# Keys' fold beside the forward transform in two buffers, and VectorE's step woven anew

## The chip, the cores and the metric

The kernel runs on one core of one Trainium2 chip, as one launch. The metric is the device time of that core in microseconds. Five engines work from queues of their own: TensorE (PE), VectorE (DVE), ScalarE (ACT), GpSimd (POOL) and SyncE (SP), which issues all the transfers.

## The reference

The input x holds 64 sequences of 32 tokens with 256 features, ctx 257 context rows of 192 features for each sequence. Three residual blocks follow each other, each on a layer norm of x:

- Cross attention with a state space block. `scores = (x Wq)(ctx Wk)^T / sqrt(32)` for 4 heads; of the 257 scores of each row the 32 largest go through a softmax, the mean over the heads weighs `ctx Wv`, and the result c_t gives scales and shifts (film) ahead of and behind a long convolution over the 32 tokens (in the reference by FFT). Then `xt = x + y`, `h = gelu(norm(xt) W1 + b1) W2 + b2` with 1024 hidden units, and a norm of `xt + h`.
- Self attention over 32 tokens with one head of 256 features.
- A mixture of 8 experts with 128 hidden units each: gates are the softmax of the two largest router logits (a product and a cosine), and all experts are computed and weighed with their gates.

All is float32. The output has the shape of x.

## The kernel before, in words

Four sequences make a tile of 128 rows, 16 tiles in all. The loop `run(step)` has 18 steps, and in step n four tiles are at work: `a` = n (scores and top 32), `b` = n - 1 (head mean, film, transform, W1), `c` = n - 2 (W2 and self attention) and `dd` = n - 3 (experts); `following` is tile n + 1, which exists up to n = 14. Each engine has one `step` function, its instructions run in exactly the order written, and `wait(engine, s[name], count)` holds an engine until another has counted the semaphore up. `link(...)` makes VectorE wait for its own instruction before it goes on. `Tile.count(per, more)` is per x tile + more, None (no wait) if that isn't positive.

The keys are folded away: for each tile, `query` makes qT = Wq^T x^T on TensorE (L1089) from the transposed tokens xT, ScalarE copies it to SBUF (L634), and `keyed` (the fold) multiplies it with Wk on TensorE (L1099, L1104, on 32 rows of the array for each head) into four PSUM banks, from which ScalarE copies qk1 and qk2 (L641). `scores` (L1116) and `scores_end` (L1122, L1125) multiply qk1 and qk2 with the transposed context, two sequences at a time (q = 0, 1).

PSUM has eight banks: SS (two, the scores), BB = B0 and B1, PC = PA and C0, D0 and D1. The fold writes SS and PC.

TensorE's list in a full step: W2 of c (`down`, L1159), transposes of xl3 for dd (L1082), scores(a, 0), router (L1194), the head mean `am` of b (L1201, from prob and wsel), first half of expert layer one with am's transposes and z (L1219) between, film (L1237, L1238), transpose of the gates (L1241), scores(a, 1), forward transform (L1254), scores_end(a, 1), experts 0 and 1 (L1153), inverse transform (L1264), transposes of xl2, film out (L1271, L1272), the product qk_w (L1277), the values (L1279), experts 2 and 3, scores of the second attention (L1289), **query(following)**, experts 4 to 7, its weighted values (L1305, from pT_blk), transposes of hn, expert bias (L1151), output product (L1316), first half of W1 (L1136), **keyed(following)**, second half of W1.

VectorE's list: norm xl3; the last of the four searches for eight maxima (`find8`) and their replacement (`take8`) of b, second pair; `probs(b, 1)` (L825, L829); xt2 and its statistics (L865, L781, L782); `maxima` and `take` of a, first pair; router logits; u_c and x1 (L887 to L896) with statistics; gates (L902 to L904); xf (L913, L914); had (L924, L925), the transform's product, which reads BB and PC; maxima of the second pair; the sums `gated` over the experts (L844 to L852); yb and xt (L940 to L943) with statistics; softmax of the second attention up to pT_blk (L952 to L960); hn (L963); x2 (L970) with statistics; `probs(a, 0)`; searches of the second pair.

GpSimd's list (L571 to L612): `weights(b, 1)` (wsel, L580), xb_c, roots of norms 1 and 2 (L553 to L556), the inputs' norms of following, norm 0 of b, norm 3 of c and its length (L564 to L569), weights(a, 0), xt_b (L607), out_sb of dd (L612). ScalarE's list holds the copies out of PSUM, GELU and Exp; a load of the function's table stands ahead of each change between these two, and L702 runs a GELU of one column early. SyncE (L330 to L341) issues for each step the load of xT, after a wait for z the contexts of tile n + 1, and, when GpSimd has written out_sb, the output.

## Time and profile before

| | us |
|---|---|
| median of three runs | 601.24 (599.11 to 605.0) |
| the profiled execution, its own time | 601.02 |
| its span, first to last instruction | 599.2 |
| TensorE busy | 550.1 (92%) |
| VectorE busy | 497.5 (83%) |
| ScalarE busy | 292.6 (49%) |
| GpSimd busy | 282.3 (47%) |
| mean granted TensorE clock | 0.972 |

The own time is 1.8 us more than the span: what lies ahead of the first and behind the last instruction. Sums are made against the 601.02. The chain of work that ended last is TensorE for 77% of the span. Timelines give the start of each group of like instructions on one engine, how long the group took, its source line, and in brackets the idle time of the engine ahead of it with the instruction that ended it. TensorE carries out each float32 product as two instructions, so `x16` of L1136 are 8 products.

### The profile page before, as it was taken

What the parts mean: (1) busy time and instruction counts of PE and PEld (TensorE: products, weight loads), DVE (VectorE), ACT (ScalarE), POOL (GpSimd) and SP (SyncE); (2) the same over time, 40 slices, a digit from 0 to 9 for tenths busy, and PEclk for the clock granted to TensorE, in tenths of its full rate; (3) what the DMA queues carried; (4) which work ended last, traced back from release to release, by engine and by line L of the source; (5) the groups of instructions that cost most, each with busy time, mean ns of one, the idle gap of its engine ahead of it and who ended that gap; (6) DMA issues with size and microseconds to landing.
All of it is one profiled execution on the core that took longest, in us unless ns stands there. A gap on an engine that the chain in (4) does not pass through costs nothing.

```text
span 599.2 us, 13091 instructions
## 1 busy us (share of the span) xinstructions
PE 550.1 (92%) x4558; PEld 406.0 (68%) x4558; DVE 497.5 (83%) x1761; ACT 292.6 (49%) x768; POOL 282.3 (47%) x662
## 2 busy tenths in 40 slices
PE   2588487999999999999999999999999999989877
PEld 2344264868686877778786868686868687766755
DVE  7997877689898999989899999898999899966433
ACT  3132242364646565555546463646464656434522
POOL 7755147525445362626363636353544535251621
PEclk9998898899999999999999999999999999989988
DMA  8488203030403030301213030303030300000000
GB/s 269 76 311 340 79 1 122 2 113 2 131 2 131 1 128 4 100 33 59 73 25 108 19 113 20 112 19 114 2 131 2 131 1 10 2 10 2 9 1 18
DMA packets 17957, 42.33 MB, mean 71 GB/s; under 512 B 2770, under 2 KB 9570, under 8 KB 17380
## 3 DMA queue, kind: packets, MB, share of 16 engines
q1 hardware_dynamic: 17892, 41.51, 20.7%
q8 instruction: 36, 0.59, 0.4%
q14 instruction: 29, 0.24, 0.1%
HBM read 39.37 MB, written 2.13 MB: 69 GB/s over the span
## 4 chain that ended last, share of the span: by engine, by line
PE 77%; DVE 3%; issue 3%; POOL 3%; ACT 2%; POOLq 0%; DVEq 0%
PE D L1136 9%; PE BB L1136 9%; PE BB L1159 8%; PE D L1153 8%; PE SS L1116 4%; PE SS L1122 3%; PE PC L1277 3%; PE PC L1316 2%; PE PC L1279 2%; PE BB L1237 2%; PE BB L1238 2%; PE BB L1272 2%; PE BB L1271 2%; PE PC L1219 2%; PE BB L1254 2%
## 5 line engine op out<-in xcount | busy, mean ns | idle before, releaser
L553 POOL TENSOR_SCALAR var_in<-mv 128x1 f32<-128x1 f32 x64 | 14.0, 219 | 238.4 <-DVE mv L782 140.9
L817 DVE MATCH_REPLACE8 work<-top,work 128x257 f32<-128x257 f32 x192 | 77.5, 412 | 0.0
L1136 PE MATMUL D<-ang,e_w 128*128 128x128 f32 x512 | 73.6, 292 | 0.0
L1136 PEld LDWEIGHTS D<-ang,e_w 128*128 128x128 f32 x512 | 65.6, 202 | 10.1 <-issue 10.1
L811 DVE MAX8 top<-work 128x8 f32<-128x257 f32 x192 | 71.1, 412 | 0.0
L1153 PE MATMUL D<-expw,ang 128*128 128x256 f32 x256 | 66.0, 389 | 1.2 <-ACT ang L628 0.9
L1136 PE MATMUL BB<-ang,w 128*128 128x128 f32 x512 | 65.0, 282 | 0.9 <-ACT ang L709 0.9
L1136 PEld LDWEIGHTS BB<-ang,w 128*128 128x128 f32 x512 | 62.1, 196 | 3.1 <-ACT ang L709 1.3
L628 ACT ACTIVATE ang<-BB,cols 128x128 f32<-128x128 f32 x128 | 36.5, 367 | 50.9 <-PE BB L1136 50.9
L1159 PE MATMUL BB<-expw,ang 128*128 128x256 f32 x256 | 57.9, 379 | 0.0
L649 ACT ACTIVATE expo<-SS,nmax,srs 128x257 f32<-128x257 f32 x64 | 32.7, 562 | 51.5 <-DVE work L797 51.3
L1153 PEld LDWEIGHTS D<-expw,ang 128*128 128x128 f32 x256 | 45.7, 190 | 12.8 <-issue 4.5
L1159 PEld LDWEIGHTS BB<-expw,ang 128*128 128x128 f32 x256 | 47.4, 190 | 5.8
L850 DVE SCALAR_TENSOR_TENSOR ang<-D,gate,ang 128x256 f32<-128x256 f32 x96 | 41.7, 476 | 1.1 <-PE D L1153 1.1
L1116 PE MATMUL SS<-ctx_t,qk 128*128 128x257 f32 x128 | 35.5, 402 | 7.3 <-ACT expo L649 6.1
L555 POOL TENSOR_TENSOR rstd<-var_in,mhalf 128x1 f32<-128x1 f32 x64 | 36.3, 567 | 5.3
L649 ACT ACT_TABLE_LOAD x28 | 35.9, 1283 | 0.5
L628 ACT ACTIVATE ang<-D,cols 128x128 f32<-128x128 f32 x128 | 35.7, 355 | 0.5 <-PE D L1136 0.3
L1116 PEld LDWEIGHTS SS<-ctx_t,qk 128*128 128x128 f32 x128 | 23.3, 201 | 16.0 <-issue 13.9
L825 DVE SCALAR_TENSOR_TENSOR prob<-work,expo 128x257 f32<-128x257 f32 x64 | 32.6, 546 | 0.0
L580 POOL TENSOR_SCALAR wsel<-head,rsum_row,tm_tile 128x32 f32<-128x32 f32 x64 | 23.6, 380 | 14.5 <-issue 13.1
L790 DVE MAX8 top<-SS 128x8 f32<-128x257 f32 x64 | 23.9, 414 | 4.6 <-PE SS L1125 4.6
(262 smaller groups left out, 1238.5 us busy)
## 6 DMA issues: line engine op xcount, KB each, us to landing
ctx_n<-in_ctx_n SPq DMA_DIRECT2D x16, 768.0 KB, 4.3
ctx_t<-in_ctxT SPq DMA_DIRECT2D x16, 514.0 KB
ctx_t<-in_ctxT SPq DMA_DIRECT2D x16, 257.0 KB
xT<-in_xT SPq DMA_DIRECT2D x16, 128.0 KB, 2.5
x_all<-in_x SPq DMA_DIRECT2D x4, 512.0 KB, 9.2
out<-out_sb SPq DMA_DIRECT2D x16, 128.0 KB, 1.7
ctx_l<-in_ctx_l SPq DMA_DIRECT2D x16, 96.0 KB, 5.1
w<-in_W SPq DMA_DIRECT2D x1, 1024.0 KB
```

The lines of the kernel that those rows point to most:

```text
L555: link(tt(rstd[k][:, 0:1], w, mhalf[:, 0:1], ALU.pow))
L628: ins = A(dst[:, k, :], bank[:, 128 * (k % 4):128 * (k % 4) + 128], ACT.Gelu, bias=bias[:, k:k + 1])
L649: A(expo[:, 2 * q + k, :], S[k][:, 0:G], ACT.Exp, bias=nmax[:, 2 * q + k:2 * q + k + 1], scale=srs[:, a.n, 2 * q + k:2 * q + k + 1]).then_ ...
L790: V.max(top[:, 2 * q + k, 0:8], S[k][:, 0:G]).then_inc(chains["top"], 1)
L811: V.max(top[:, 2 * q + k, 8 * r8:8 * r8 + 8], work[:, 2 * q + k, :]).then_inc(chains["top"], 1)
L817: V.match_replace(work[:, 2 * q + k, :], top[:, 2 * q + k, 8 * r8:8 * r8 + 8], work[:, 2 * q + k, :], TAKEN).then_inc(chains["taken"], 1)
L825: V.scalar_tensor_tensor(prob[:, 2 * q + k, :], work[:, 2 * q + k, :], TAKEN, expo[:, 2 * q + k, :], ALU.is_equal, ALU.mult, accum_out=psu ...
L850: V.scalar_tensor_tensor(acc[k % 2][:, :], bank, gate[:, k:k + 1], acc[k % 2][:, :], ALU.mult, ALU.add).then_inc(s["acc_v"], 1)
L1116: MM(S[u][:, 0:G], qk1[:, 2 * q + u, :, :].rearrange("p h t -> p (h t)"), ctx_t1[a.p][:, 2 * q + u, :], start=True, stop=False)
L1136: ins = MM(bank[:, 128 * m:128 * m + 128], w[:, k, at:at + 128], xs[:, 128 * k:128 * k + 128], start=k == 0, stop=k == 1)
L1153: MM(bank, act2[:, k, :], e_w2[:, k, :], start=True, stop=True).then_inc(s["eo_mm"], 1)
L1159: ins = MM(B1[:, 0:D], act1[:, k, :], w2[:, k, :], start=k == 0, stop=k == HID // 128 - 1)
```

## The change

- The fold's results get two buffers, by the tile's parity.
- `query(following)` goes from behind the second attention's scores to behind z, and writes B1 instead of PA. `keyed(following)` goes from between the halves of W1 to behind the forward transform, and writes the right halves of BB and the left halves of PC, the other halves of the banks that the transform writes. Before the loop both keep the old banks.
- On ScalarE qT's copy goes behind zT, and the fold's four copies behind the second group of expert GELUs, ahead of the exponentials of the second pair. They take PC first and count up after two copies; the two from BB wait for the first half of had. VectorE's first half of had waits for the fold, its second for ScalarE's copies from PC. The inverse transform waits for all of it.
- On VectorE u_c and x1 take two fused operations instead of three, the first ahead of norm 1's root. Links between neighbours in the chains of logits, gates, yb, pT_blk and the statistics 2 and 3 become waits with work of other tiles between: find8 and take8 are split by sequence, `probs(a, 0)` is split so that the statistics of x2 lie between its parts, find8 of the second pair goes ahead of x2, pT_blk behind hn, and the gated sum 2 ahead of the second attention's maximum.

```diff
-            def query(a):
+            def query(a, bank=B1):
 
                 wait(act, s["qT_mm"], a.count(1, 1))
-                copy(qT[:, :], PA[:, D:D + 128], "qT_a")
-
-            def keyed(a):
+                copy(qT[:, :], bank[:, D:D + 128], "qT_a")
+
+            def keyed(a, low=BB, first=D):
 
                 wait(act, s["qk_mm"], a.count(1, 1))
-                for dst, at, n in ((qk1, 0, BT), (qk2, 128, BT // 2)):
-                    for h, banks in ((0, SS), (2, PC)):
+                wait(act, s["sc_mm"], a.count(4, -4))
+                for h, banks, shift in ((2, PC, 0), (0, low, first)):
+                    if banks is BB:
+                        wait(act, s["had_v"], a.count(2, -3))
+                    for dst, at, n in ((qk1[a.p], 0, BT), (qk2[a.p], 128, BT // 2)):
                         ins = A(dst[:, :, h:h + 2, :].rearrange("p b h t -> p h b t"),
-                                banks[:, :, at:at + T * n].rearrange("p h (b t) -> p h b t", b=n), ACT.Copy)
-                ins.then_inc(s["qk_a"], 1)
+                                banks[:, :, shift + at:shift + at + T * n].rearrange("p h (b t) -> p h b t", b=n), ACT.Copy)
+                    ins.then_inc(s["qk_a"], 1)
...
+                if following:
+                    query(following)
                 if dd:
                     gelus(act2, 0, D1, e_b1, "e1a_mm", "g2a_a", dd)
                     wait(act, s["gT_mm"], one(dd))
                     copy(gateT[0:NE, :], PA[0:NE, 0:128], "gT_a")
                     gelus(act2, 1, D0, e_b1, "e1b_mm", "g2b_a", dd)
+                if following:
+                    keyed(following)
...
+            def prob_of(a, q, k):
 
                 wait(dve, s["am_mm"], a.count(1, 0))
-                for k in range(2):
-                    wait(dve, chains["taken"], a.count(12, 6 * q + 4 + k + 1))
-                    wait(dve, s["exp_a"], a.count(4, 2 * q + k + 1))
-                    V.scalar_tensor_tensor(prob[:, 2 * q + k, :], work[:, 2 * q + k, :], TAKEN, expo[:, 2 * q + k, :], ALU.is_equal, ALU.mult,
-                                           accum_out=psum_row[:, 2 * q + k:2 * q + k + 1]).then_inc(s["prob_v"], 1)
+                wait(dve, chains["taken"], a.count(12, 6 * q + 4 + k + 1))
+                wait(dve, s["exp_a"], a.count(4, 2 * q + k + 1))
+                V.scalar_tensor_tensor(prob[:, 2 * q + k, :], work[:, 2 * q + k, :], TAKEN, expo[:, 2 * q + k, :], ALU.is_equal, ALU.mult,
+                                       accum_out=psum_row[:, 2 * q + k:2 * q + k + 1]).then_inc(s["prob_v"], 1)
+
+            def sums(a, q):
+
                 wait(dve, s["prob_v"], a.count(4, 2 * q + 2))
                 wait(dve, s["wsel_g"], a.count(4, 2 * q - 2))
                 V.reciprocal(rsum_row[:, 2 * q:2 * q + 2], psum_row[:, 2 * q:2 * q + 2]).then_inc(s["rsum_v"], 1)
 
+            def probs(a, q):
+
+                prob_of(a, q, 0)
+                prob_of(a, q, 1)
+                sums(a, q)
...
+                if c:
                     wait(dve, s["xt2_v"], one(c))
-                    stats(1, xt2[:, :], c, "st1_v")
+                    link(V.bn_stats(bn[1][:, :], xt2[:, :]))
+                    V.bn_aggr(mv[1][:, :], bn[1][:, :]).then_inc(s["st1_v"], 1)
                 if a and a.n == 3:
                     root_rows(1, N_FIRST, NT)
                 if a:
                     maxima(a, 0)
+                if c:
+                    wait(dve, s["st1_v"], one(c))
+                    V.scalar_tensor_tensor(u_c[:, :], xt2[:, :], mv[1][:, 0:1], gout[:, :], ALU.subtract, ALU.mult).then_inc(chains["u"], 1)
+                if a:
                     take(a, 0)
...
-                    link(V.scalar_tensor_tensor(logit[:, :], dots[:, NE:2 * NE], inorm[:, :], dots[:, 0:NE], ALU.mult, ALU.add))
+                    V.scalar_tensor_tensor(logit[:, :], dots[:, NE:2 * NE], inorm[:, :], dots[:, 0:NE], ALU.mult, ALU.add).then_inc(chains["best"], 1)
+                if a:
+                    find8(a, 0, 1)
+                if dd:
+                    wait(dve, chains["best"], dd.count(2, 1))
                     V.max(best[:, :], logit[:, :]).then_inc(chains["best"], 1)
...
+                    take8(a, 0, 1)
+                if dd:
+                    wait(dve, chains["best"], dd.count(2, 2))
+                    V.tensor_scalar(nbest[:, :], best[:, 0:1], -1.0, None, ALU.mult).then_inc(s["nbest_v"], 1)
...
                 if c:
                     wait(dve, s["rs1_g"], one(c))
-                    V.tensor_scalar(u_c[:, :], xt2[:, :], mv[1][:, 0:1], rstd[1][:, 0:1], ALU.subtract, ALU.mult).then_inc(chains["u"], 1)
-                if dd:
-                    wait(dve, chains["best"], one(dd))
-                    V.tensor_scalar(nbest[:, :], best[:, 0:1], -1.0, None, ALU.mult).then_inc(s["nbest_v"], 1)
-                if c:
-                    wait(dve, chains["u"], c.count(2, 1))
-                    V.tensor_tensor(u_c[:, :], u_c[:, :], gout[:, :], ALU.mult).then_inc(chains["u"], 1)
-                    wait(dve, chains["u"], c.count(2, 2))
                     wait(dve, s["xb_g"], one(c))
-                    V.tensor_tensor(x1[:, :], u_c[:, :], xb_c[:, :], ALU.add).then_inc(s["x1_v"], 1)
+                    wait(dve, chains["u"], one(c))
+                    V.scalar_tensor_tensor(x1[:, :], u_c[:, :], rstd[1][:, 0:1], xb_c[:, :], ALU.mult, ALU.add).then_inc(s["x1_v"], 1)
+                if dd:
+                    wait(dve, s["ed_a"], one(dd))
+                    V.scalar_tensor_tensor(pg[:, :], logit[:, :], best[:, 1:2], e_d[:, :], ALU.is_ge, ALU.mult, accum_out=sum_d[:, :]).then_inc(chains["gate"], 1)
+                if c:
                     wait(dve, s["x1_v"], one(c))
-                    stats(2, x1[:, :], c, "st2_v")
-                if dd:
-
-                    wait(dve, s["ed_a"], one(dd))
-                    link(V.scalar_tensor_tensor(pg[:, :], logit[:, :], best[:, 1:2], e_d[:, :], ALU.is_ge, ALU.mult, accum_out=sum_d[:, :]))
-                    link(V.reciprocal(rsum_d[:, :], sum_d[:, :]))
+                    V.bn_stats(bn[2][:, :], x1[:, :]).then_inc(chains["bn2"], 1)
+                if dd:
+                    wait(dve, chains["gate"], dd.count(2, 1))
+                    V.reciprocal(rsum_d[:, :], sum_d[:, :]).then_inc(chains["gate"], 1)
+                if c:
+                    wait(dve, chains["bn2"], one(c))
+                    V.bn_aggr(mv[2][:, :], bn[2][:, :]).then_inc(s["st2_v"], 1)
+                if dd:
+                    wait(dve, chains["gate"], dd.count(2, 2))
                     V.tensor_scalar(gate[:, :], pg[:, :], rsum_d[:, :], None, ALU.mult).then_inc(s["gate_v"], 1)
...
+                if a:
+                    take8(a, 0, 2, (0,))
+                if b:
                     wait(dve, s["fwd_mm"], one(b))
+                    if following:
+                        wait(dve, s["qk_mm"], one(following))
                     if b.n == 0:
                         dve.wait_ge(s["kf_sb"], 1)
                     kern_two = kern_f[:, :].rearrange("p (o b) -> p o b", o=1).broadcast_to([NF, 2, D])
-                    V.tensor_tensor(had[0:NF, 0:2, :], BB[0:NF, :, 0:D], kern_two, ALU.mult)
+                    V.tensor_tensor(had[0:NF, 0:2, :], BB[0:NF, :, 0:D], kern_two, ALU.mult).then_inc(s["had_v"], 1)
+                    if following:
+                        wait(dve, s["qk_a"], following.count(2, 1))
                     V.tensor_tensor(had[0:NF, 2:4, :], PC[0:NF, :, D:2 * D], kern_two, ALU.mult).then_inc(s["had_v"], 1)
...
-                    take8(a, 0, 2)
-                if b:
-
+                    take8(a, 0, 2, (1,))
+                if b:
                     wait(dve, s["y_a"], one(b))
                     wait(dve, s["y_mm"], one(b))
-                    link(V.tensor_tensor(yb[:, :], yb[:, :], B1[:, 0:D], ALU.mult))
-                    link(V.tensor_tensor(yb[:, :], yb[:, :], B1[:, D:2 * D], ALU.add))
+                    V.tensor_tensor(yb[:, :], yb[:, :], B1[:, 0:D], ALU.mult).then_inc(chains["y"], 1)
+                if b:
+                    wait(dve, chains["y"], b.count(2, 1))
+                    V.tensor_tensor(yb[:, :], yb[:, :], B1[:, D:2 * D], ALU.add).then_inc(chains["y"], 1)
+                if a:
+                    find8(a, 0, 3, (0,))
+                if b:
+                    wait(dve, chains["y"], b.count(2, 2))
                     wait(dve, s["xln_g"], one(b))
                     V.tensor_tensor(xt[:, :], yb[:, :], xln[b.n % 3][:, :], ALU.add).then_inc(s["xt_v"], 1)
+                if a:
+                    find8(a, 0, 3, (1,))
+                if b:
                     wait(dve, s["xt_v"], one(b))
                     link(V.bn_stats(bn[0][:, :], xt[:, :]))
                     V.bn_aggr(mv[0][:, :], bn[0][:, :]).then_inc(s["st0_v"], 1)
-                if a:
-                    find8(a, 0, 3)
-                if c:
-
+                if dd:
+                    gated((2,))
+                if c:
                     wait(dve, s["s_mm"], one(c))
                     V.reduce_max(nmax_c[:, :], C0[:, D:D + T], AXX, negate=True).then_inc(s["nmaxc_v"], 1)
                 if dd:
-                    gated(range(2, 4))
+                    gated((3,))
                 if c:
                     wait(dve, s["pc_a"], one(c))
                     link(V.reciprocal(rsum_c[:, :], sum_c[:, :]))
                     link(V.tensor_scalar(pn_c[:, :], p_c[:, :], rsum_c[:, :], None, ALU.mult))
-                    link(V.transpose(pT_c[:, :], pn_c[:, :]))
-                    V.tensor_tensor(pT_blk[:, :, :], pT_c[:, :].rearrange("p (o t) -> p o t", o=1).broadcast_to([128, BT, T]), block_mask[:, :, :], ALU.mult).then_inc(s["pt_v"], 1)
+                    V.transpose(pT_c[:, :], pn_c[:, :]).then_inc(chains["pT"], 1)
                 if b:
                     wait(dve, s["rs0_g"], one(b))
                     V.tensor_scalar(hn[:, :], xt[:, :], mv[0][:, 0:1], rstd[0][:, 0:1], ALU.subtract, ALU.mult).then_inc(s["hn_v"], 1)
+                if c:
+                    wait(dve, chains["pT"], one(c))
+                    V.tensor_tensor(pT_blk[:, :, :], pT_c[:, :].rearrange("p (o t) -> p o t", o=1).broadcast_to([128, BT, T]), block_mask[:, :, :], ALU.mult).then_inc(s["pt_v"], 1)
                 if dd:
                     gated(range(4, 6))
                 if a:
                     take8(a, 0, 3)
+                    find8(a, 1, 1)
                 if c:
                     wait(dve, s["o2_mm"], one(c))
                     V.tensor_tensor(x2[c.p][:, :], x1[:, :], C0[:, 0:D], ALU.add).then_inc(s["x2_v"], 1)
+                if a:
+                    prob_of(a, 0, 0)
+                if c:
                     wait(dve, s["x2_v"], one(c))
-                    stats(3, x2[c.p][:, :], c, "st3_v")
-                if a:
-                    probs(a, 0)
-                    top8(a, 1, 1)
+                    V.bn_stats(bn[3][:, :], x2[c.p][:, :]).then_inc(chains["bn3"], 1)
+                if a:
+                    prob_of(a, 0, 1)
+                if c:
+                    wait(dve, chains["bn3"], one(c))
+                    V.bn_aggr(mv[3][:, :], bn[3][:, :]).then_inc(s["st3_v"], 1)
+                if a:
+                    sums(a, 0)
+                    take8(a, 1, 1)
                 if dd:
                     gated(range(6, 8))
...
-            def query(a):
+            def query(a, bank=B1):
 
                 wait(pe, ld_xT[a.p], a.half(16, 16))
                 for k in range(2):
-                    ins = MM(PA[:, D:D + 128], wq[:, k, :], xT[a.p][:, k, :], start=k == 0, stop=k == 1)
+                    ins = MM(bank[:, D:D + 128], wq[:, k, :], xT[a.p][:, k, :], start=k == 0, stop=k == 1)
                 ins.then_inc(s["qT_mm"], 1)
 
-            def keyed(a):
+            def keyed(a, low=BB, first=D):
 
                 wait(pe, s["qT_a"], a.count(1, 1))
-                wait(pe, s["mr1_v"], a.count(4, 0))
-                wait(pe, s["exp_a"], a.count(4, 0))
-                for h, bank in enumerate((S[0], S[1], PA, C0)):
+                if low is SS:
+                    wait(pe, s["mr1_v"], a.count(4, 0))
+                    wait(pe, s["exp_a"], a.count(4, 0))
+                banks = (low[:, 0, first:first + DV], low[:, 1, first:first + DV], PA[:, 0:DV], C0[:, 0:DV])
+                for h, bank in enumerate(banks):
                     rows = slice(DH * h, DH * h + DH)
...
+                if following:
+                    if c:
+                        wait(pe, s["xt2_v"], one(c))
+                    if a.n == 1:
+                        pe.wait_ge(s["kt_sb"], 1)
+                    query(following)
...
+                    if following:
+                        wait(pe, s["qT_a"], one(following))
                     for k, bank in enumerate((B0[:, 0:D], B1[:, 0:D], PA[:, D:2 * D], C0[:, D:2 * D])):
                         rows = slice(T * k, T * k + T)
                         ins = MM(bank[0:NF, :], dft_x[rows, :], xf[rows, :], start=True, stop=True)
                     ins.then_inc(s["fwd_mm"], 1)
+                if following:
+                    if c:
+                        wait(pe, s["x2_v"], c.count(1, 0))
+                    keyed(following)
...
-                    wait(pe, s["had_v"], one(b))
+                    wait(pe, s["had_v"], b.count(2, 2))
+                    if following:
+                        wait(pe, s["qk_a"], following.count(2, 2))
...
-                if following:
-                    if dd:
-                        wait(pe, s["gT_a"], one(dd))
-                    query(following)
...
-                if following:
-                    if c:
-                        wait(pe, s["x2_v"], one(c))
-                    keyed(following)
```

## Rows read from the trace of the kernel before

**Rows 1.** The busy time of one step's length in mid run; us, busy by engine, clock, DMA share.

```profile
271.50:303.10 31.60, 31.60 (x276) 23.91 (x275) 28.70 (x106) 17.73 (x47) 15.25 (x38) 1.00 0.19 63
```

**Rows 2.** TensorE's timeline; start us, us, engine line operation, idle time before.

```profile
330.23 1.95 PE L1136 MATMUL BB<-ang,w 128*128 128x128 f32 x16
332.11 0.38 PE L1099 MATMUL SS<-qT,head 32*128 32x128 f32 x2
...
332.54 0.27 PE L1104 MATMUL SS<-qT,head 32*64 32x64 f32 x2
...
332.84 2.05 PE L1136 MATMUL BB<-ang,w 128*128 128x128 f32 x16
334.73 3.62 PE L1159 MATMUL BB<-expw,ang 128*128 128x256 f32 x16
...
340.68 0.64 PE L1201 MATMUL PC<-prob,wsel 128*32 128x257 f32 x8
```

**Rows 3.** VectorE's timeline in a full step.

```profile
306.92 0.94 DVE L825 SCALAR_TENSOR_TENSOR prob<-work,expo 128x257 f32<-128x257 f32 x1
...
322.88 0.42 DVE L940 TENSOR_TENSOR ang<-ang,BB 128x256 f32<-128x256 f32 x1
...
324.71 0.18 DVE L946 BATCH_NORM_AGGREGATE mv<-bn 128x2 f32<-128x6 f32 x1
...
331.35 0.18 DVE L782 BATCH_NORM_AGGREGATE mv<-bn 128x2 f32<-128x6 f32 x1
331.46 0.43 DVE L825 SCALAR_TENSOR_TENSOR prob<-work,expo 128x257 f32<-128x257 f32 x1
...
331.81 0.42 DVE L825 SCALAR_TENSOR_TENSOR prob<-work,expo 128x257 f32<-128x257 f32 x1
```

**Rows 4.** GpSimd's timeline beside rows 2.

```profile
331.62 0.32 POOL L553 TENSOR_SCALAR var_in<-mv 128x1 f32<-128x1 f32 x1 [4.67 <-DVE mv L782]
...
338.25 0.91 POOL L612 TENSOR_TENSOR out_sb<-ang 128x256 f32<-128x256 f32 x1
339.82 0.71 POOL L580 TENSOR_SCALAR wsel<-head,rsum_row,tm_tile 128x32 f32<-128x32 f32 x2 [0.66 <-issue]
```

**Rows 5.** TensorE's timeline in the step without a following tile.

```profile
519.91 3.73 PE L1136 MATMUL BB<-ang,w 128*128 128x128 f32 x32
523.48 3.62 PE L1159 MATMUL BB<-expw,ang 128*128 128x256 f32 x16
```

**Rows 6.** VectorE's timeline in the last but one step.

```profile
563.71 0.41 DVE L887 TENSOR_SCALAR ang<-ang,mv,rstd 128x256 f32<-128x256 f32 x1 [1.41 <-POOL rstd L408]
...
565.54 0.18 DVE L782 BATCH_NORM_AGGREGATE mv<-bn 128x2 f32<-128x6 f32 x1
...
567.79 0.41 DVE L917 TENSOR_SCALAR ang<-ang,mv,rstd 128x256 f32<-128x256 f32 x1 [1.49 <-POOL rstd L408]
```

**Rows 7.** GpSimd's timeline in the last steps.

```profile
554.51 0.19 POOL L553 TENSOR_SCALAR var_in<-mv 128x1 f32<-128x1 f32 x1 [4.98 <-DVE mv L782]
...
560.21 0.72 POOL L612 TENSOR_TENSOR out_sb<-ang 128x256 f32<-128x256 f32 x1
```

**Rows 8.** TensorE's timeline in a full step, from the head mean on.

```profile
312.66 1.16 PE L1136 MATMUL D<-ang,e_w 128*128 128x128 f32 x8
...
322.61 1.05 PE L1277 MATMUL PC<-ang,qk_w 128*128 128x128 f32 x8
...
325.60 0.71 PE L1089 MATMUL PC<-xT,head 128*128 128x128 f32 x4
...
327.98 0.65 PE L1305 MATMUL PC<-ang,pT_blk 128*32 128x64 f32 x32
```

**Rows 9.** ScalarE's timeline in the same step.

```profile
320.97 1.02 ACT L649 ACTIVATE expo<-SS,nmax,srs 128x257 f32<-128x257 f32 x2 [1.59 <-DVE work L797]
```

**Rows 10.** The queue of SyncE in the same step.

```profile
307.98 0.43 SPq L334 DMA_DIRECT2D xT<-in_xT  x1
```

**Rows 11.** The page's DMA issues; the last number is us to landing.

```profile
xT<-in_xT SPq DMA_DIRECT2D x16, 128.0 KB, 2.5
```

53 lines of the change are left out of this document (23 added, 30 removed).

## The prediction

> **What bounds the kernel now.** I read the busy time by stretch first, then TensorE's own timeline over one step, then the timelines of VectorE, GpSimd and ScalarE beside it. In the middle of the run one pass of the loop takes 31.6 us and TensorE is busy for all of it, VectorE for 28.7, ScalarE for 17.7, GpSimd for 15.2, with the clock at its full level [rows 1]. So a step is as long as TensorE's list, and whatever is moved in that list costs its full time unless it removes another gap. But GpSimd, busy for half the step, is not free of the path. I name three points of TensorE's list: E, where the first half of the W1 product starts (330.23); M, where the head mean starts (L1201, 340.68); and S, where the second attention's scores L1289 leave TensorE. From E to M is 10.45 us [rows 2]. Beside that runs a second line: x2 and its statistics on VectorE end at 331.53, GpSimd then works without a break from 331.62 to 339.16 (root of norm 3, length, a pair of wsel, xt_b, out_sb), has 0.66 idle, makes the second pair of wsel and ends at 340.53, and M starts 0.15 later [rows 3, 4]. GpSimd has only that 0.66 to lose.
>
> **The change part by part, for one step.** It is made in three stretches, since each has another end.
>
> E to M. The fold (L1099, L1104) leaves its place between the W1 halves. With it, E to the start of W2 is 334.73 - 330.23 = 4.50 [rows 2]; in the step that has no following tile, and so no fold, the same is 523.48 - 519.91 = 3.57 [rows 5]. That removes 0.93, and TensorE alone would reach M 9.52 behind E. GpSimd does not let it. M needs wsel of the second pair, which stands in GpSimd's queue behind the whole row above, and that row begins at the aggregate of norm 3. The change puts two prob operations between x2 and that aggregate: 0.35 each (331.46 to 331.81) [rows 3]; it saves two gaps of dependent neighbours, 0.46 from start to start where linked (four links from 563.71 to 565.54) [rows 6] against 0.35, some 0.12 each. The aggregate ends 0.70 - 0.24 = 0.46 later, 1.30 + 0.46 = 1.76 behind E. Then 0.09 to GpSimd, 7.54 of its row, 0.08 and 0.71 for wsel, 0.15 to TensorE: M at 10.33. In the last steps, with less beside it, the row without wsel took 560.93 - 554.51 = 6.42 [rows 7]; with 0.67 for the pair it is 7.09, and M at 9.88. I take 10.15, nearer to the row of the full step since VectorE stays as full. Term: -0.30, ends -0.57 and -0.12. TensorE waits about 0.6 there, which it did not before. VectorE's own part gets earlier (the fourth maximum search and a fused operation are gone from this stretch), so it is not last.
>
> The Trainium skill (SBUF — State Buffer, Who interferes with whom) says that a VectorE operation with both inputs in SBUF and a GpSimd one that reads SBUF exclude each other for their whole length. The trace agrees: the second prob took 0.94 beside out_sb where others take 0.43 [rows 3, 4].
>
> M to S. The query product now stands behind z: four instructions at the rate of the W1 half, 1.89 / 16 x 4 = 0.47 [rows 2]; lower end 0, if the gap between tile shapes behind z takes it in whole, upper end 0.71, the whole group in its old place [rows 8]. The fold now stands behind the forward transform: 332.11 to 332.84 is 0.73 of its own [rows 2]. Lower end 0.30, its last part alone (332.54 to 332.84), if its first part hides behind the transform's last rows; upper end 0.93. Neither was hidden before by anything in TensorE's list. Term: +1.20.
> Behind the fold comes a relay. Counted from F, the fold's end on TensorE: VectorE reads the transform's lower bank, ScalarE copies the upper banks, both then change places, and then come the maxima and the exponentials. ScalarE's copies end about F + 1.5, the load of the exponential's table (1.28) at F + 2.8, and VectorE's first replacement lets the exponential go at F + 2.8 as well. Two exponentials at 0.46 and the copy of xT2 end at F + 4.1; its weights are then wanted at F + 4.2. Cost nothing, cover 0.1 at most. Before, the exponential waited 1.59 for VectorE with its table loaded [rows 9]; the four copies now use that up. The load follows the copies because it is placed at the next function that needs it, as here ahead of the exponential's wait.
> The inverse transform now waits for both halves of had and the copies (F + 1.5); it stands at F + 1.8 behind the scores' end and two experts. Nothing.
>
> S to the block product L1305. S is 325.60, where the query starts before the change. L1305 came at 327.98, 2.38 later, with the query in it [rows 8]. Without the query TensorE would be there at 2.38 - 0.47 = 1.91. But pT_blk is now written behind hn, and hn waits for norm 0. The yb chain started 0.27 behind the product L1277 (322.61) and its aggregate ended at 324.89 [rows 3, 8], 2.01 later; with two maximum searches woven in it takes 2.39. Root and return take 565.72 to 567.79 = 2.07 [rows 6]. So hn starts 0.27 + 2.39 + 2.07 = 4.73 behind L1277, that is S + 1.74, pT_blk ends 0.33 + 0.29 later, and the product starts at S + 2.42. Term +0.04; lower end -0.31 if only the softmax chain counted. The query's going gains nothing here. The first gate product moved ahead of the softmax maximum pays: it lets experts 6 and 7 go without a wait.
>
> **The rest.** VectorE's fused u and x1 save one operation and several gaps a step, all ahead of waits for TensorE that grow by the same. Only where no other tile is left are they on the path: from 563.71 to 565.54 there are four links, two of which go, -0.9 once [rows 6]. The two buffers for qk take no time; they remove waits that TensorE met long before. SyncE's queue keeps its order; the transposed tokens' load is issued at 307.98 behind the output, and such a load lands in 2.5 [rows 10, 11], while TensorE left z for the place that the query now takes at 312.66 [rows 8]: 2.2 of cover, less 0.46 for the later output and 0.3 for the earlier M. What goes beyond these 1.4 the query would wait. The setup keeps its old banks.
>
> **Sum.** -0.30 + 1.20 + 0.04 = +0.94. Twelve full steps (tiles 3 to 14): +11.3. The first two with a following tile have no out_sb ahead of wsel and get the full 0.93 back: 2 x 0.31 = +0.6. The step without a following tile: -0.1. Tail -0.9. Together +10.9 on the profiled execution's own 601.02, which is 0.2 below the median of the three runs: **612 us**. With the ends of the terms: from -0.57 + 0 + 0.30 - 0.31 = -0.58 a step (about 593) to -0.12 + 0.71 + 0.93 + 0.1 = +1.62 (about 620), which wants every term at its end.
>
> **The rivals.**
> *GpSimd keeps up* (0.28). If its row shrinks below 6.7, M is where TensorE puts it and a step costs -0.93 + 1.20 + 0.04 = +0.31: 14 x 0.31 - 0.9, 604. For it: without its pair of wsel the row was 6.42 in the last steps; against: with the pair it is 7.09 even there, 0.4 too long.
> *Faster* (0.15). The mechanism is TensorE's list itself: the gap at the W1 halves is worth 0.93, and a fold on the same 32-row tiles as the transform ahead of it may cost only 0.30. With GpSimd keeping up and pT_blk in time, -0.93 + 0.47 + 0.30 - 0.31 = -0.47: 593. It decides where fold and query together cost less than what the two old places give back. For it: all other terms are real gaps in the trace; against: it needs three things at once.
> *The relay breaks* (0.08). The xT2 copy comes late by about 0.5, as after one more handover of the two-step kind or a longer load, and TensorE waits at L1277 on top of my sum: 618. Were the table load ahead of the copies after all, it would be up to 1.28 a step. For it: cover of 0.1 only.
> *No gain from weaving* (0.06). The gap between dependent VectorE operations would be the operation's own and not the wait's; then the aggregate comes 0.70 later, +0.24 a step, 615. The trace is against it: linked operations start 0.46 apart, prob after prob 0.35.
> The Trainium skill (VectorE: DVE Perf Modes, The DRAIN you can't avoid) says that the next operation cannot issue before the pipe is empty and that the semaphore costs nothing extra. By that, weaving saves nothing and the sum would be this last rival's; the rows just named speak for 0.12.
> *My forecast* (0.43), own range 604 to 619, of which 0.08 lies under 607.
>
> **How the numbers follow.** The bound of 1% is about what a measurement of this kernel can tell from no change, 6 us. Slower: 0.35 + 0.08 + 0.06 = 0.49. Same: 0.28 + 0.08 = 0.36. Faster: 0.15. The range is 598 to 619: it takes in the second case, the relay's 618 and nearly all of the upper bound, and leaves out most of the faster one.
>
> **What would show it.** M 10.1 behind E, with TensorE's wait named as wsel and GpSimd without the 0.66 of idle ahead of it; W1 to W2 in 3.57; the fold's time behind the transform near 0.73; the block product still 2.4 behind S with the wait named pT_blk; a step of 32.5. Wrong would be: no wait at L1201 (the GpSimd step fell), a fold under 0.5, a wait at L1277 on ScalarE over 0.3 (the relay), or a step under 31.6.

## The result

In runs on one chip beside the kernel before, the changed kernel took **610.3 us** (median of 4 runs, 608.91 to 611.21), the kernel before 603.12 (4 runs, 599.11 to 605.21). The ratio is 1.012, with a 95% interval from 1.009 to 1.0149. The forecast was 612. The profiled execution took 611.21, its span is 609.4, the mean granted clock 0.966.

### The profile page after: what moved, and what is told of

The parts are those of the page before. It is cut to its first block, busy times and chain, and to the rows that moved or that the text cites. A ratio compares the mean times of both kernels' runs of the same rounds, so it can differ in the third digit from the quotient of the medians.

```text
span 609.4 us, 13116 instructions
## 1 busy us (share of the span) xinstructions
PE 542.5 (89%) x4558; PEld 403.4 (66%) x4558; DVE 480.1 (79%) x1745; ACT 294.6 (48%) x768; POOL 287.5 (47%) x662
## 4 chain that ended last, share of the span: by engine, by line
PE 44%; DVE 21%; POOL 13%; issue 8%; ACT 1%; DVEq 0%; POOLq 0%
PE D L1176 9%; DVE work L815 5%; DVE top L809 5%; PE PC L1366 2%; PE D L1193 2%; POOL wsel L580 2%; PE SS L1156 2%; DVE prob L822 2%; PE BB L1326 2%; PE BB L1284 2%; PE BB L1283 2%; PE BB L1325 2%; PE PC L1259 2%; DVE ang L855 2%; POOL rstd L555 2%
## 5 line engine op out<-in xcount | busy, mean ns | idle before, releaser
L809 DVE MAX8 top<-work 128x8 f32<-128x257 f32 x192 | 73.0, 414 | 0.0
L1176 PE MATMUL D<-ang,e_w 128*128 128x128 f32 x512 | 71.0, 285 | 0.0
L1176 PEld LDWEIGHTS D<-ang,e_w 128*128 128x128 f32 x512 | 64.1, 198 | 6.8 <-issue 6.8
L1176 PE MATMUL BB<-ang,w 128*128 128x128 f32 x512 | 63.1, 284 | 0.9 <-ACT ang L714 0.9
L855 DVE SCALAR_TENSOR_TENSOR ang<-D,gate,ang 128x256 f32<-128x256 f32 x96 | 43.0, 476 | 6.5 <-PE D L1193 4.8
L580 POOL TENSOR_SCALAR wsel<-head,rsum_row,tm_tile 128x32 f32<-128x32 f32 x64 | 30.0, 478 | 5.9 <-issue 4.5
L623 ACT ACTIVATE ang<-D 128x256 f32<-128x256 f32 x16 | 6.1, 383 | 43.4 <-PE D L1120 43.4
```

Of the source, the lines that this page charges most:

```text
L580: nc.gpsimd.tensor_scalar(wsel[:, k, :], sel[:, :], rsum_row[:, k:k + 1], tm_tile[:, k:k + 1], ALU.mult, ALU.mult).then_inc(s["wsel_g"], 1)
L809: V.max(top[:, 2 * q + k, 8 * r8:8 * r8 + 8], work[:, 2 * q + k, :]).then_inc(chains["top"], 1)
L855: V.scalar_tensor_tensor(acc[k % 2][:, :], bank, gate[:, k:k + 1], acc[k % 2][:, :], ALU.mult, ALU.add).then_inc(s["acc_v"], 1)
L1176: ins = MM(bank[:, 128 * m:128 * m + 128], w[:, k, at:at + 128], xs[:, 128 * k:128 * k + 128], start=k == 0, stop=k == 1)
```

## The profile after

The busy time of one step, from one start of the W1 product to the next; columns as in [rows 1].

```profile
307.76:340.23 32.47, 31.23 (x274) 23.85 (x273) 27.53 (x104) 17.87 (x47) 15.66 (x37) 1.00 0.19 61
```

A step is 32.47 us instead of 31.60. TensorE, which was busy for all of the step, now has idle time in it. The view of waits names it: in us in total, times, longest.

```profile
PE PC L1241 <- POOL wsel L580: 11.1, 13, 1.8
PE PC L1355 <- DVE pT_blk L992: 9.6, 16, 2.5
```

TensorE's timeline over that step, the part that answers to [rows 2, 8]; the last row is the next step's start, cut by the window.

```profile
307.76 3.73 PE L1176 MATMUL BB<-ang,w 128*128 128x128 f32 x32
311.33 3.62 PE L1199 MATMUL BB<-expw,ang 128*128 128x256 f32 x16
...
318.11 0.64 PE L1241 MATMUL PC<-prob,wsel 128*32 128x257 f32 x8 [0.78 <-POOL wsel L580]
...
321.68 0.71 PE L1127 MATMUL BB<-xT,head 128*128 128x128 f32 x4
322.23 1.06 PE L1176 MATMUL D<-ang,e_w 128*128 128x128 f32 x8
...
327.09 0.46 PE L1302 MATMUL BB<-ang,cols 32*96 32x256 f32 x2
...
327.60 0.27 PE L1139 MATMUL BB<-qT,head 32*128 32x128 f32 x2
...
328.23 0.70 PE L1162 MATMUL SS<-ctx_t,qk 64*128 64x257 f32 x4
...
335.60 1.99 PE L1193 MATMUL D<-expw,ang 128*128 128x256 f32 x8
...
338.05 0.65 PE L1355 MATMUL PC<-ang,pT_blk 128*32 128x64 f32 x32 [0.46 <-DVE pT_blk L992]
...
340.23 0.94 PE L1176 MATMUL BB<-ang,w 128*128 128x128 f32 x7
```

With the fold gone, W1 to W2 takes 3.57 us. But M is at 318.11, 10.35 behind E, because TensorE waits 0.78 for wsel. The fold stands behind the transform (327.60 to 328.23), and S (335.60) is 17.49 behind M, where it was 16.52. The block product comes 2.45 behind S, with a wait for pT_blk.

GpSimd in the same step, which answers to [rows 4]:

```profile
309.58 0.19 POOL L553 TENSOR_SCALAR var_in<-mv 128x1 f32<-128x1 f32 x1 [4.71 <-DVE mv L1010]
...
314.61 1.28 POOL L580 TENSOR_SCALAR wsel<-head,rsum_row,tm_tile 128x32 f32<-128x32 f32 x2
...
316.54 0.72 POOL L612 TENSOR_TENSOR out_sb<-ang 128x256 f32<-128x256 f32 x1
317.25 0.70 POOL L580 TENSOR_SCALAR wsel<-head,rsum_row,tm_tile 128x32 f32<-128x32 f32 x2
```

The 0.66 of idle time ahead of the second pair of wsel is gone, and the first pair takes 1.28 instead of some 0.7. VectorE's timeline shows what stands beside it, and answers to [rows 3]:

```profile
309.31 0.17 DVE L1010 BATCH_NORM_AGGREGATE mv<-bn 128x2 f32<-128x6 f32 x1
...
314.62 0.42 DVE L822 SCALAR_TENSOR_TENSOR prob<-work,expo 128x257 f32<-128x257 f32 x1
...
314.96 0.43 DVE L822 SCALAR_TENSOR_TENSOR prob<-work,expo 128x257 f32<-128x257 f32 x1
...
316.68 0.42 DVE L870 TENSOR_TENSOR ang<-ang,BB 128x256 f32<-128x256 f32 x1 [1.08 <-POOL ang L607]
...
332.87 0.42 DVE L959 TENSOR_TENSOR ang<-ang,BB 128x256 f32<-128x256 f32 x1 [0.26 <-PE BB L1326]
333.32 0.42 DVE L962 TENSOR_TENSOR ang<-ang,BB 128x256 f32<-128x256 f32 x1
333.66 0.42 DVE L809 MAX8 top<-work 128x8 f32<-128x257 f32 x1
...
337.38 0.41 DVE L989 TENSOR_SCALAR ang<-ang,mv,rstd 128x256 f32<-128x256 f32 x1 [0.22 <-POOL rstd L408]
337.71 0.28 DVE L992 TENSOR_TENSOR pT_blk<-pT_c,cols 128x128 f32<-128x128 f32 x1
```

Both prob operations run at 0.42 and 0.43, where before one of them took 0.94. Now it is GpSimd's first pair of wsel that stands still: the starts (314.61 and 314.62) do not tell who came first, the lengths do. Then xt2 (L870) waits 1.08 for GpSimd's xt_b. Below, hn waits 0.22 for its root and pT_blk comes only behind it.

That changes which input of M comes last. In the kernel before, beside [rows 4], VectorE sums up the second pair of prob, which wsel needs, in

```profile
339.49 0.17 DVE L829 RECIPROCAL rsum_row<-psum_row 128x2 f32<-128x2 f32 x1
```

and GpSimd's second pair of wsel starts at 339.82, 0.16 behind its end. So GpSimd's 0.66 of idle time there is a wait for VectorE, whose prob was held up beside out_sb. In the changed kernel this sum is done at 315.60, 1.65 ahead of that pair (317.25), and the length of GpSimd's own row is what counts.

Where the span's 10.2 us lie, read from the starts of the head mean on TensorE (L1201 before, L1241 after), us:

| stretch | before | after | change | forecast |
|---|---|---|---|---|
| start to the first head mean | 53.50 | 56.85 | +3.35 | 0 |
| to the third | 65.86 | 66.36 | +0.50 | +0.6 |
| 12 full steps | 379.41 | 389.72 | +10.31 | +11.3 |
| the step without a following tile | 31.60 | 31.48 | -0.12 | -0.1 |
| to the end | 68.83 | 64.99 | -3.84 | -0.9 |

The first and the last line are mostly the clock. In the setup, ahead of every instruction that was moved, two product groups ran in the profiled execution of the kernel before as

```profile
29.24 1.98 PE L1359 MATMUL D<-had,one 1*65 1x512 f32 x4
31.15 3.70 PE L1363 MATMUL BB<-wff,e_w 128*128 128x512 f32 x8
```

and in that of the changed kernel as

```profile
29.45 3.67 PE L1405 MATMUL D<-had,one 1*65 1x512 f32 x4
33.05 6.58 PE L1409 MATMUL BB<-wff,e_w 128*128 128x512 f32 x8
```

that is, at about half the rate: the granted clock of these stretches is 1.00 before and 0.50 to 0.55 after, 1.2 instead of 2.4 GHz for most of it, which makes 4.6 us. At the other end the kernel before lost some 2.75 us more in the same way: in the last tiles the product qk_w and the values took 3.26 us from start to start before and 1.86 after (clock 0.55 and 1.00), the last transposes and router products 1.87 and 1.38, and the stretch from there to the end 15.21 and 14.35. So the two profiled executions differ at both ends by the clock, and the steps between them are what can be compared. The medians differ by 7.2 us and not by 10.2; the kernel before alone varies by 6 us from run to run, and what its slower runs lose was not seen in a trace.

## The experiments

**Theory 1**, the forecast's: per step, M is set by GpSimd's row, which the aggregate of norm 3 starts 0.46 later; query and fold cost their time on TensorE; pT_blk behind hn sets the block product. **Rivals**: TensorE's list alone makes the time, or VectorE's new order does. The first three kernels each mend one place of the changed kernel, and the fourth all of them.

**1. The statistics of x2 straight.** The two prob operations no longer stand between x2 and its aggregate.

```diff
-                if a:
-                    prob_of(a, 0, 0)
                 V.bn_stats(bn[3][:, :], x2[c.p][:, :]).then_inc(chains["bn3"], 1)
-                if a:
-                    prob_of(a, 0, 1)
                 V.bn_aggr(mv[3][:, :], bn[3][:, :]).then_inc(s["st3_v"], 1)
+                if a:
+                    prob_of(a, 0, 0)
+                    prob_of(a, 0, 1)
```

> The changed kernel with one part undone: the statistics of x2 and their aggregate stand directly behind x2 again, and both prob operations behind them. Theory 1 (the wait at the head mean is GpSimd's row, which starts at this aggregate): the aggregate ends 1.30 behind E instead of 1.72, the head mean comes at about E + 9.95 instead of 10.35, 12 steps x 0.4: 605 us. Theory 2 (the moved fold and query cost TensorE their time, and the wait at the head mean is only where it shows): within 1.5 us of the changed kernel's 610. Theory 3 (weaving saves, straight order costs VectorE its gaps back): 611 to 612.

Measured: 610.45 us (4 runs), ratio 1.0117 [1.0096, 1.0137]. Nothing came back. In its trace E is at 307.38 and M at 317.67 = E + 10.29, with 0.71 of wait. GpSimd did start 0.43 earlier, E + 1.39. Its timeline, and then VectorE's:

```profile
308.77 0.32 POOL L553 TENSOR_SCALAR var_in<-mv 128x1 f32<-128x1 f32 x1 [4.28 <-DVE mv L1005]
...
316.81 0.71 POOL L580 TENSOR_SCALAR wsel<-head,rsum_row,tm_tile 128x32 f32<-128x32 f32 x2 [0.66 <-issue]
```

```profile
314.62 0.95 DVE L822 SCALAR_TENSOR_TENSOR prob<-work,expo 128x257 f32<-128x257 f32 x1
...
315.50 0.94 DVE L822 SCALAR_TENSOR_TENSOR prob<-work,expo 128x257 f32<-128x257 f32 x1
...
316.48 0.17 DVE L829 RECIPROCAL rsum_row<-psum_row 128x2 f32<-128x2 f32 x1
```

The prob operations now meet xt_b and out_sb, take 0.95 and 0.94, and the sum that wsel needs starts at E + 9.10 instead of E + 7.67, 1.43 later. GpSimd's 0.66 of idle is back: it waits for that sum. So taking the later aggregate back does not bring M back. VectorE's prob and GpSimd's row shut each other out, and moving the row's start by 0.4 only changes who waits.

**2. The output row late.** GpSimd makes out_sb behind the second pair of wsel instead of ahead of it; since SyncE would else wait for that output ahead of the transposed tokens' load, that load is issued ahead of the output.

```diff
                 if b:
                     weights(b, 1)
+                summed()
...
-                if dd:
-                    nc.gpsimd.tensor_tensor(out_sb[dd.p][:, :], acc[0][:, :], acc[1][:, :], ALU.add).then_inc(s["fin_g"], 1)
+                held[0] = dd
```

The new helper summed makes the sum that the step before left in held.

> The changed kernel, but GpSimd makes out_sb behind the second pair of wsel of the following step instead of ahead of it, and SyncE issues the transposed tokens' load ahead of its wait for the output, so that the load isn't late. Theory 1: GpSimd's row is 0.72 shorter and the head mean comes where TensorE would start it by itself, E + 9.6 instead of 10.35; 12 or 13 steps x 0.75: 601 us. Theory 2: the time is given back at the next wait (the block product, or the relay before the product L1331), 607 or more.

Measured: 602.49 us (10 runs), ratio 0.9993 [0.9973, 1.0013]; steps of 31.80. TensorE, then GpSimd:

```profile
304.23 3.73 PE L1189 MATMUL BB<-ang,w 128*128 128x128 f32 x32
...
313.89 0.64 PE L1254 MATMUL PC<-prob,wsel 128*32 128x257 f32 x8
```

```profile
313.04 0.70 POOL L595 TENSOR_SCALAR wsel<-head,rsum_row,tm_tile 128x32 f32<-128x32 f32 x2
313.71 0.72 POOL L584 TENSOR_TENSOR out_sb<-ang 128x256 f32<-128x256 f32 x1
```

M is 9.66 behind E, and the view shows no wait. One 0.72 us operation in GpSimd's queue, which nothing in the step needs, had cost 0.69 of the fold's 0.93. That confirms the part of theory 1 that counts: in the changed kernel GpSimd's row ends the wait, and its length is what matters. It still ends last by a little: M stands 0.15 behind the end of wsel (313.74), as in the kernel before, and 0.70 behind the router's products, where it was 0.57 before.

**3. The block first.** VectorE writes pT_blk ahead of hn.

```diff
-                if b:
-                    wait(dve, s["rs0_g"], one(b))
-                    V.tensor_scalar(hn[:, :], ...)
                 if c:
                     wait(dve, chains["pT"], one(c))
                     V.tensor_tensor(pT_blk[:, :, :], ...)
+                if b:
+                    wait(dve, s["rs0_g"], one(b))
+                    V.tensor_scalar(hn[:, :], ...)
```

> The changed kernel with pT_blk ahead of hn again, all else as changed. Theory 1 (the block product waits for norm 0 through hn): it starts at about S + 2.0 instead of 2.45, the wait on pT_blk goes from 0.46 to near 0, 14 steps x 0.45: 604 us. Rival (the chain of the second attention's softmax itself ends last there): it starts at S + 2.3 or later, 608 or more.

Measured: 606.11 us (5 runs), ratio 1.0049 [1.0032, 1.0066]; steps of 32.34. TensorE, then VectorE:

```profile
330.89 1.99 PE L1193 MATMUL D<-expw,ang 128*128 128x256 f32 x8
332.84 0.65 PE L1355 MATMUL PC<-ang,pT_blk 128*32 128x64 f32 x32
...
333.95 0.70 PE L1191 MATMUL D<-e_b,gateT 128*128 128x256 f32 x2
...
335.35 0.83 PE L1176 MATMUL BB<-ang,w 128*128 128x128 f32 x6
```

```profile
332.49 0.29 DVE L989 TENSOR_TENSOR pT_blk<-pT_c,cols 128x128 f32<-128x128 f32 x1
...
333.02 0.87 DVE L855 SCALAR_TENSOR_TENSOR ang<-D,gate,ang 128x256 f32<-128x256 f32 x2
```

The block product comes 1.95 behind S without a wait, 0.50 earlier, but the next W1 is 2.51 behind it, where it was 2.18. The expert bias product (L1191) follows VectorE's gated sums, which read its bank, within 0.06 of their end at 333.89. So 0.33 of the 0.50 goes back at once in the trace: the stretch is bound by VectorE's list, of which only the order was changed. In time it came out between theory 1 (604) and the rival (608): the mend brought 4 us, more than the steps explain (12 x 0.14 by their mean). In the two traces 3.86 of 4.76 us lie ahead of the third head mean, where the granted clock from 20 to 40 us is 1.00 here and 0.56 to 0.59 in the changed kernel; whether the executions without a trace differ in the same way is open.

**4. All three.**

> All three edits on the changed kernel: statistics of x2 straight, out_sb late, pT_blk ahead of hn. Theory 1: TensorE's list alone sets the step: the head mean at E + 9.55, the block product at S + 2.0, a step of 31.6 - 0.93 + 0.97 - 0.4 = 31.2; 610 - 14 x 1.2 = 594 us, faster than both kernels. The statistics add nothing to out_sb once the head mean is not waiting. Rival (VectorE or the relay binds as soon as these waits go): a step of 31.6 or more, 599 or more.

Measured: 600.04 us (4 runs), ratio 0.9945 [0.9927, 0.9964]: faster than before by half a per cent, but 6 us short of what was expected. TensorE's timeline shows one reason:

```profile
309.04 0.64 PE L1252 MATMUL PC<-prob,wsel 128*32 128x257 f32 x8 [0.19 <-POOL wsel L595]
```

M is at E + 9.76, 0.1 later than with the output row late alone, because with the straight statistics one prob is shut out again (0.95). A further 0.11 is missing because M was expected at 9.55 and even without this comes at 9.66. The last reason is the 0.33 that experiment 3 gives back.

**5. The late output and the block first, statistics woven** as in the changed kernel.

> out_sb late and pT_blk first on the changed kernel, with the statistics of x2 woven as changed. Theory 1, now with the exclusion: without the earlier aggregate the pair of prob runs beside wsel and not beside xt_b, so the head mean comes at E + 9.65 instead of 9.77 of the three mended; some 1 to 2 us under that: 598.5 us. Rival (woven or straight statistics don't matter once out_sb is late): 600, as the three mended.

Measured: **597.6 us** (4 runs, 595.38 to 598.89), ratio 0.9905 [0.9869, 0.994], faster than both kernels. TensorE:

```profile
300.06 3.73 PE L1189 MATMUL BB<-ang,w 128*128 128x128 f32 x32
...
309.72 0.64 PE L1254 MATMUL PC<-prob,wsel 128*32 128x257 f32 x8
...
327.21 1.99 PE L1206 MATMUL D<-expw,ang 128*128 128x256 f32 x8
329.15 0.65 PE L1368 MATMUL PC<-ang,pT_blk 128*32 128x64 f32 x32
```

M is 9.66 behind E and the block product 1.94 behind S, both without a wait in the view. The two mends add up (0.68 and 0.14 a step alone, 0.86 together). Against experiment 4 the woven statistics are the better order in the trace, by 0.10 at M and 0.14 a step; in time the intervals of the two ratios overlap.

**6. TensorE's and ScalarE's part alone.** The fold, the query and the copies as in the changed kernel, VectorE in its old order with only the two waits that the new banks want.

> The changed kernel's TensorE and ScalarE (fold and query moved, two buffers), with VectorE's step as before except for the waits that had needs. Theory 1 (the forecast's stretches, with VectorE and GpSimd shutting each other out at the second pair of prob and out_sb): the head mean stays at E + 10.3 to 10.5 though the fold has left the stretch, the stretch from there to S is 0.97 longer, the block product waits for the gated sums: a step of 32.4, 611 to 614 us. Rival (VectorE's new order is what costs): 604 or less. Rival (the new order hides much of the move's cost): over 616.

Measured: 614.1 us (4 runs), ratio 1.0169 [1.0128, 1.021]; steps of 32.63. E is at 305.59, and

```profile
316.10 0.64 PE L1210 MATMUL PC<-prob,wsel 128*32 128x257 f32 x8 [0.94 <-POOL wsel L580]
```

is 10.51 behind it: M does not move forward at all (10.45 before), TensorE only changes 0.93 of fold for 0.94 of wait. The price of the change is here. The transform to the scores' end takes 1.13. The last input is VectorE's sum, as in the kernel before and not as in the changed one: out_sb ends at 314.57, the second prob beside it took 0.94, the sum ends at 315.07, and wsel starts 0.17 later, after 0.66 of idle time. So with VectorE's old order, where the aggregate is not late, M is held all the same.

**7. VectorE's part alone**, everything else as before.

> The kernel before, with VectorE's new order and fused operations alone; fold and query stay. Theory 1: TensorE's list sets the step, so the step stays at 31.6 though VectorE is less busy by 1 us a step; only the last but one step gains 0.9: 600 to 603 us, no difference that can be measured. Rival (the new order costs through hn ahead of pT_blk or the later statistics): 606 or more.

Measured: 602.23 us (10 runs), ratio 1.001 [0.9975, 1.0046]; steps of 31.61, M 10.43 behind E and no wait. Fusing and weaving alone is worth nothing in a step that TensorE's list fills. On top of experiment 6 it is worth 0.15 a step; in time that is 614.1 against 610.3, and the intervals of the two ratios overlap.

**8, 9. The query where TensorE waits anyway.** On top of the late output, the query product goes behind the second attention's scores, one tile ahead. In the first version its first instance stands in the setup right behind the second fold; in the second it stands behind the kernel's transform, with the load of its tokens issued ahead of the late token loads.

```diff
-                if following:
-                    query(following)
...
+                if next_tile(following):
+                    query(next_tile(following), PA)
```

> out_sb late, pT_blk behind hn as changed, and the query product back behind the second attention's scores, but one tile further ahead (for tile n + 2), where TensorE waits 0.46 for pT_blk anyway. Theory 1: the stretch from the head mean to S gets 0.45 shorter, the block product stays at S + 2.45 with the wait filled by the query: a step of 31.79 - 0.45 = 31.35, 602.5 - 14 x 0.45 = 596 us, faster than before by 1%. Rival (the wait is not cover, since ScalarE's copy of qT or the gated sums push it out): the block product at S + 2.8 or more, 600 or more.

Measured: 608.56 us (3 runs; a fourth took 617.75), ratio 1.01 [1.0062, 1.0139], a miss. Steps are 31.50, 0.30 less than in experiment 2, where 0.45 was expected: from M to the film product is 5.82, against 6.13 in the changed kernel but 5.69 in the kernel before. And the view of waits has a new row:

```profile
PE PC L1141 <- DMA xT<-in_xT: 11.1, 1, 11.1
```

In the setup TensorE stood 11.1 us before the tokens of the third tile, whose load is queued behind the weights.

> The changed kernel with the output row behind the next step's selection weights, and with the query product put behind the second attention's scores (TensorE waits there for the relay in any case), one step ahead; this time xT of the third tile is loaded ahead of the late token loads, and its product in the setup stands behind the kernel's transform, so that the setup no longer waits 11 us for that load. Nothing left out. Theory (the query at 0.45 to 0.55 is the part of the change's price on TensorE that can be hidden where TensorE is idle): step 31.5 against 31.8, about 597 to 599 us, ratio 0.992 to 0.996. Rival (a second wait in the setup takes its place, or the loads that it is moved past come late): 601 to 606 us with the same steps.

Measured: 603.45 us (10 runs, 597.73 to 606.74), ratio 0.9996 [0.9966, 1.0026]. That wait is gone and steps are 31.50 again, but the time is the rival's, no better than in experiment 2. The profiled execution was the longest of the ten; in it the two steps up to the third head mean are 5.9 longer than in experiment 2's trace, more than the steps behind them gain (12 x 0.29), with a granted clock of 0.73 instead of 1.00 in their first 10 us. What the other nine lose stays open.

**10, 11. A dose of GpSimd.** One more 128x256 addition, 0.72 us, ahead of xt_b, in the kernel before and in the changed one.

```diff
+                    nc.gpsimd.tensor_tensor(twice[:, :], xt[:, :], b2[:, :], ALU.add)
                     nc.gpsimd.tensor_tensor(xt_b[:, :], xt[:, :], b2[:, :], ALU.add)
```

> The kernel before, with one more addition of 128x256 in GpSimd's row, into a tile that nobody reads, just ahead of the sum xt_b (about 0.72 us of GpSimd in each step; nothing of the computation is left out). Theory 1 (GpSimd's row is the last input of the head mean only where its 0.66 us of idle ahead of the output row is used up): the addition first fills that idle time, the selection weights end at most 0.1 to 0.2 later, and the time is 601 to 606 us, ratio 1.000 to 1.007. Rival (GpSimd's row already sets the head mean in the kernel before): 12 steps by 0.7, about 610 us.

Measured: 605.88 us (4 runs), ratio 1.006 [1.0037, 1.0082]; steps of 31.81, 0.19 more than before. TensorE's waits at the head mean are small:

```profile
311.96 0.64 PE L1203 MATMUL PC<-prob,wsel 128*32 128x257 f32 x8 [0.20 <-POOL wsel L581]
```

So of the 0.72 the kernel before could take 0.5 without a wait: the dose fills the 0.66 of idle time [rows 4].

> The changed kernel with the same extra addition in GpSimd's row (nothing left out). Theory 1 (in the changed kernel the row has no idle time left and its selection weights end the wait of the head mean): each full step is 0.7 longer, 12 steps make 8 to 9 us, so 618 to 620 us, ratio about 1.028. Rival (the 0.78 us wait of the head mean is a matter of the order on TensorE, and would be filled otherwise): no change from 610 us.

Measured: 630.01 us (4 runs), ratio 1.0478 [1.0431, 1.0525]. Theory 1 has the sign and the place, but twice its size was measured. TensorE in two steps that follow each other:

```profile
327.16 1.09 PE L1243 MATMUL PC<-prob,wsel 128*32 128x257 f32 x8 [1.45 <-POOL wsel L581]
328.18 2.08 PE L1178 MATMUL D<-ang,e_w 128*128 128x128 f32 x8
...
361.85 0.64 PE L1243 MATMUL PC<-prob,wsel 128*32 128x257 f32 x8 [1.45 <-POOL wsel L581]
362.42 1.16 PE L1178 MATMUL D<-ang,e_w 128*128 128x128 f32 x8
```

and the busy time of a stretch behind the first of them, the granted clock third from the end (from 361.8 to 366, behind the second, it is 1.00):

```profile
327.90:330.30 2.40, 2.40 (x14) 2.12 (x11) 2.40 (x12) 0.39 (x1) 1.84 (x6) 0.50 0.21 55
```

M is at E + 11.02 in both, 0.67 more than in the changed kernel: what GpSimd's row gets longer goes to M nearly one for one (0.67 of 0.72). Four of the twelve full steps are 33.15 to 33.20, the 32.48 and the dose. The other eight are 34.69 to 34.84: in them TensorE, after the 1.45 us wait, runs its next products at half rate, 1.2 GHz, which costs another 1.6 each. 12 x 0.67 + 8 x 1.6 is 20.8; the twelve steps together are 21.0 longer, and the medians differ by 19.7. Behind the changed kernel's own waits of 0.78 no full step shows this.

All kernels side by side; the step is the mean of the twelve full ones. The row before is that of the result's runs; each ratio is against the kernel before in the runs of its own round, whose medians lie between 602.09 and 603.12.

| kernel | E to M | wait at M | step | time | ratio |
|---|---|---|---|---|---|
| before | 10.45 | 0 | 31.62 | 603.12 | 1 |
| after | 10.35 | 0.78 | 32.48 | 610.3 | 1.012 |
| 1 statistics straight | 10.29 | 0.71 | 32.42 | 610.45 | 1.0117 |
| 2 output late | 9.66 | 0 | 31.80 | 602.49 | 0.9993 |
| 3 block first | 10.34 | 0.77 | 32.34 | 606.11 | 1.0049 |
| 4 all three | 9.76 | 0.19 | 31.76 | 600.04 | 0.9945 |
| 5 output late, block first | 9.66 | 0 | 31.62 | 597.6 | 0.9905 |
| 6 TensorE's part alone | 10.51 | 0.94 | 32.63 | 614.1 | 1.0169 |
| 7 VectorE's part alone | 10.43 | 0 | 31.61 | 602.23 | 1.001 |
| 8 query ahead, on 2 | 9.66 | 0 | 31.50 | 608.56 | 1.01 |
| 9 the same, setup mended | 9.66 | 0 | 31.50 | 603.45 | 0.9996 |
| 10 before with the dose | 10.65 | 0.15 to 0.20 | 31.81 | 605.88 | 1.006 |
| 11 after with the dose | 11.02 | 1.45 | 34.23 | 630.01 | 1.0478 |

The best kernel's full step is no shorter than before. Its trace is 2.1 us shorter than that of the kernel before, and two places behind the full steps account for it: the step without a following tile is 30.75 instead of 31.60, and from the last head mean to the film product it is 5.69 instead of 7.32: that head mean waited 1.15 instead of 1.96, and no half-rate products follow. The rest, start and tail, cancels within 0.4.

## Why the prediction was right, and where it was not

The time, the sign and the place of the wait came as forecast; the terms of the sum did not all do so. The forecast's +10.9 was for the profiled execution, which came out at +10.2, but with +4.6 and -2.75 of clock at the ends that no term foresaw; by the medians the change cost 7.2.

- **E to M**: forecast -0.30 with M at E + 10.15 and ends of 9.88 and 10.33; measured -0.10, M at E + 10.35, just past the upper end. TensorE's wait is named wsel and GpSimd's idle time is gone, as the forecast said. The step that was mis-sized is the choice of 10.15: that the row would shrink toward that of the last steps. The full sum of the rows, 10.33, is what came. One reason for it fell too: the aggregate did come late (E + 1.72 where 1.76 was forecast), but experiment 1 took that back and M gained 0.06, and in experiment 6 it was never late and M came at 10.51. The durations were taken as fixed, while in fact the first pair of wsel grew by 0.57, as it now stands beside prob, and out_sb, which no longer does, shrank by 0.19. The clash with prob was read in [rows 3, 4], but only as VectorE's loss: that GpSimd's 0.66 of idle time was the wait for VectorE's sum was not seen. The rival in which GpSimd keeps up wanted a row under 6.7: it was 7.68 from 309.58 to 317.26. TensorE's own part of -0.93 stands: in the trace of experiment 3, in a step where nothing waits, the third head mean comes 10.40 behind E, where it was 11.33 before.
- **M to S**: forecast +1.20, measured +0.97. The query was 0.45 (0.47 forecast). The mis-sized term is the fold: 0.52 where 0.73 was taken, from 1.14 for transform and fold together against 0.62 for the transform before. The reason given for the lower end holds for half of this: the fold starts 0.51 behind the transform's start, 0.11 before the transform's old 0.62 are over. The other 0.10 is within the fold (its second products start 0.11 behind its first, 0.21 in the old place). The relay held: L1331 stands without a wait, and the transposed tokens' load was in time.
- **S to the block product**: +0.07 where +0.04 was forecast (2.45 for 2.42), with the wait named pT_blk. That it could be had back was not asked by the forecast, and experiment 3 shows how little: 0.17 of 0.50.
- **The step**: +0.87 (32.47) for +0.94 (32.5), because a term 0.20 too low, one 0.23 too high, and 0.07 gained behind the block product (2.18 for 2.25) nearly cancel. That the total fits is partly luck.
- **No gain from weaving** (the rival) fell. Linked operations of 128x256 start 0.45 apart (332.87 to 333.32), unlinked ones 0.34 (333.32 to 333.66). By the measurement in the Trainium skill (VectorE: DVE Perf Modes, The DRAIN you can't avoid) a semaphore costs nothing extra, and both distances would be equal; the same section also says that a next operation which is not held starts earlier, and the trace agrees with that, by 0.11.
- **The ends**: the first steps +0.50 (forecast +0.6), but both traces ran part of them at half rate, the kernel before in its output product (1.90 for some 1.0) and the changed one in W1 (4.80 for 3.73), so the +0.50 is no test. The step without a following tile came at -0.12 (-0.1). The tail's own part was forecast as -0.9; -3.84 was measured, of which 2.75 is the clock, and where the forecast had it, in the last but one step between the first expert products (561.47 and 575.13) and the product qk_w (569.17 and 582.13), it is -0.70. No term for the setup was in the sum, and the clock took 4.6 us there in this execution.

The rule that a VectorE operation with both inputs in SBUF and a GpSimd one that reads SBUF exclude each other (the Trainium skill, SBUF — State Buffer, Who interferes with whom) has to be priced on both sides, and the trace agrees with it on both: prob grows to 0.95 or wsel's pair to 1.28.

## What to carry to other kernels

Before giving TensorE back a gap, ask which engine's row ends just behind it, and sum that row with what can shut it out; then look in its queue for work that nobody waits for, since moving one such operation (0.72 us) was worth 7.8 us here. Two operations that exclude each other are one queue: pulling one forward delays the other, so order them by who is needed first. A wait on TensorE can cost more than its length, so try a dose of the suspected delay on both kernels and read the steps, not only the total.
